# Row-group fp32 scores, unrolled layers and a fused expert stage in a two-layer transformer kernel

### What is the reference?

```python
# x: (16, 256, 128) fp32
x = x + LN(attn1(LN(x)))          # 16 heads of 8 channels; softmax over the 256 tokens of a batch element
x = x + LN(ffn(LN(x)))
# attn1(u) = softmax(q k^T * 128**-0.5) v @ w_o.T + b_o + u,  q, k, v = split(u @ w_qkv.T + b_qkv)
# ffn(u):  y = LN(u + mha(u)) * g1 + be1     # 4 heads of 32; attends over the 16 batch elements
#          e = argmax(y @ Wg.T)              # one of 8 experts per token
#          z = LN(y + relu(y @ W1[e] + b1[e]) @ W2[e] + b2[e]) * g2 + be2
```

### Which lines change?

Layer 1 keeps q and k in fp32. A head's 8 channels lie in one of four groups of 32 rows; three heads share a group, and a masked copy of the keys (`km`, made on GpSimd) keeps the one wanted. The score products read 24 to 27 rows of one row group; neighbouring heads of the order lie in different groups. The three-way splits and the stacking DMAs go; the maxima stay one fp32 row, brought in by DMA as before. Layers 1 and 2 are unrolled. Expert weights and a blank sorted list (all of it, rows of 144 numbers with the token's number in one) are written during layer 1. The last tiles are sorted in chunks of four. In the expert stage the hidden layer comes out transposed (four products of 128 columns), so its transposes go; its bias is folded into a maximum and a bias row of the output product. The two closing normalisations run in groups of up to four tiles, a few tiles behind the products, and each tile is added onto the output in DRAM by an indirect DMA with addition, onto layer 1's result, which was stored there.

```diff
+        def place(h):
+
+            return (0, 32 * (h % 4), h // 4) if h < 12 else (1, 32 * (h % 4), 0)
+
...
+        def keys(b, h, rows, cols):
+            tile, at, i = place(h)
+            m = b % SLOTS
+            return km[at:at + rows, m, i, cols] if tile == 0 else kraw[at:at + rows, m, 1, cols]
+
...
+        def queries(b, h, rows, cols):
+            tile, at, _ = place(h)
+            return q[at:at + rows, b % SLOTS, tile, cols]
 
...
+            def scores_for_max(b, n):
+
+                h = n ^ 2
+                if n == 0:
+                    pe.wait_ge(S["q_ok"], 2 * b + 2)
+                    pe.wait_ge(S["k_ok"], b + 1)
+                    pe.wait_ge(S["km_ok"], b + 1)
+                pe.wait_ge(S["a_free"], count(16 * b + n - 1))
+                depth = 24 if h < 12 else C1
                 for c in range(2):
+                    last = T.matmul(psA[:, n % 2, c * L1:(c + 1) * L1],
+                                    queries(b, h, depth, slice(c * P, (c + 1) * P)),
+                                    keys(b, h, depth, slice(0, L1)), start=True, stop=True)
+                last.then_inc(S["a_full"], 1)
+
+            def scores(b, h):
+
+                if h % HALF == 0:
+                    pe.wait_ge(S[f"mrow{h // HALF}"], 32 * (b + 1))
+                if b < LAST or h < 3:
+                    pe.wait_ge(S["b_free"], count(16 * b + h - 2))
+                elif h < 5:
+                    pe.wait_ge(S["a_free"], 16 * B1)
+                else:
+                    pe.wait_ge(S["b_free"], 16 * b + h - 4)
+                depth = 26 if h < HALF else 27
+                for c in range(2):
+                    last = T.matmul(bank_of(b, h)[:, c * L1:(c + 1) * L1],
+                                    keys(b, h, depth, slice(c * P, (c + 1) * P)), queries(b, h, depth, slice(0, L1)),
                                     start=True, stop=True)
...
-            def scores_for_max(b, m, g):
-
-                if g == 0:
-                    if isinstance(b, int) and b == 2:
-                        pe.wait_ge(S["zeroed2"], 2)
-                    pe.wait_ge(S[f"stack{m // 2}"], count(stack_count(b, m)))
-                for c in range(2):
-                    pe.wait_ge(S["a_free"], count(16 * b + 2 * g + c - 1))
-                    for j in range(2):
-                        h = 2 * g + j
-                        last = T.matmul(psA[:, c, j * L1:(j + 1) * L1], qs[0:MAX_ROW, h, m, c * P:(c + 1) * P],
-                                        ks[0:MAX_ROW, h, m, :], start=True, stop=True)
-                    last.then_inc(S["a_full"], 1)
...
-            def scores(b, m, h):
-
-                if h % HALF == 0:
-                    pe.wait_ge(S[f"mrow{h // HALF}"], count(16 * (b + 1)))
-                pe.wait_ge(S["b_free"], count(16 * b + (0, -2, -1)[h] if h < 3 else 16 * b + h - 2))
-                for c in range(2):
-                    last = T.matmul(psB[:, h % 3, c * L1:(c + 1) * L1], ks[:, h, m, c * P:(c + 1) * P],
-                                    qs[:, h, m, :], start=True, stop=True)
                 last.then_inc(S["b_full"], 1)
...
-            pipeline(pe, iteration)
+            for i in range(LAST + 3):
+                iteration(i)
...
-            def last_parts(b, m):
-                pool.wait_ge(S["p2_ok"], count(b + 1))
-                G.tensor_tensor(parts[:, m // 2, 2, :, m % 2, :], rest[:, :, :], parts[:, m // 2, 1, :, m % 2, :],
-                                ALU.subtract).then_inc(S["p3_ok"], 1)
...
-            def split_max(b, hf):
-
-                src = nmax[:, :, hf * HALF:(hf + 1) * HALF]
-                n = 3 * (2 * b + hf)
-                pool.wait_ge(S["a_free"], count(16 * b + 8 * hf + 8))
-                if not isinstance(b, int) or b + hf > 0:
-                    bank, before = max_use(b, 0) if hf else max_use(b - 1, 1)
-                    pool.wait_ge(S[f"full{bank}"], count(before + 1))
-                    pool.sem_inc(S["passed"])
-                G.tensor_copy(mparts[:, :, 0, :], src).then_inc(S["split_step"], 1)
-                pool.wait_ge(S["split_step"], count(n + 1))
-                G.tensor_tensor(nmr[:, :, :], src, mparts[:, :, 0, :], ALU.subtract).then_inc(S["split_step"], 1)
-                pool.wait_ge(S["split_step"], count(n + 2))
-                pool.sem_inc(S["passed"])
-                G.tensor_copy(mparts[:, :, 1, :], nmr[:, :, :]).then_inc(S["split_step"], 1)
-                pool.wait_ge(S["split_step"], count(n + 3))
-                G.tensor_tensor(mparts[:, :, 2, :], nmr[:, :, :], mparts[:, :, 1, :],
-                                ALU.subtract).then_inc(S["mp_ok"], 1)
+            def spread(b):
+
+                pool.wait_ge(S["k_ok"], b + 1)
+                pool.wait_ge(S["b_full"], count(16 * (b - SLOTS + 1)))
+                G.tensor_tensor(km[:, b % SLOTS, :, :],
+                                kraw[:, b % SLOTS, 0, :].unsqueeze(1).broadcast_to([P, 3, L1]),
+                                rows_of[:, :].unsqueeze(2).broadcast_to([P, 3, L1]), ALU.mult).then_inc(S["km_ok"], 1)
...
+            def fill(e):
+
+                act.wait_ge(S["blank_ok"], 1)
+                lo, hi = e * REGION, (e + 1) * REGION if e < NE else LAST_ROW
+                rows = blank[:, e:e + 1, :].broadcast_to([P, NT + 1, YROW]) if e < NE else blank[:, NE:, :]
+                act.dma_start(y_sorted[lo:hi, :].rearrange("(m p) d -> p m d", p=P), rows).then_inc(blanked, 16)
...
+                if 1 <= i <= 5:
+                    for to, source in loads[2 * i - 2:2 * i]:
+                        act.dma_start(to, source, allow_slow_non_contiguous=True).then_inc(loaded, 16)
+                if 6 <= i <= 6 + NE:
+                    fill(i - 6)
+                iteration(i)
...
+            def max_rows(b, hf):
+                bank, before = turns[("max", b, hf)]
+                sp.wait_ge(S[f"free{bank}"], before + 1)
+                for k in range(2):
+                    tile, row = ((0, 24), (0, 25), (0, 26), (1, 24))[2 * hf + k]
+                    sp.dma_start(q[row:P:32, b % SLOTS, tile, :],
+                                 mT[4 * k:4 * k + 4, hf, :]).then_inc(S[f"mrow{hf}"], 16)
...
 LAST_ROW = NE * REGION + (NS - NT) * P
+YROW = P + 16
+NPAD = NE + NS - NT
 CHUNK = 8
-SORT_AT = {16: 0, 17: 1, 20: 2}
-SEND_AT = {17: (0, 0), 18: (0, 4), 19: (1, 0), 20: (1, 4), 21: (2, 0), 22: (2, 4)}
+CHUNKS = ((0, 8), (8, 8), (16, 8), (24, 4), (28, 4))
+SORT_AT = {12: 0, 16: 1, 20: 2, 22: 3}
+SEND_AT = {13: (0, 0, 2), 14: (0, 2, 2), 15: (0, 4, 2), 16: (0, 6, 2), 17: (1, 0, 2), 18: (1, 2, 2), 19: (1, 4, 2),
+           20: (1, 6, 2), 21: (2, 0, 2), 22: (2, 2, 6), 23: (3, 0, 4)}
...
-            def run(eng):
-                for t in range(8):
-                    iteration(t, t)
-                with eng.Fori(0, 2) as four:
-                    for r in range(4):
-                        iteration(four * 4 + (8 + r), r)
-                for t in range(16, NSTEP + 8):
+            def run():
+                for t in range(NSTEP + 8):
...
-            send(NT // CHUNK - 1, 0)
-            send(NT // CHUNK - 1, 4)
...
+            def hidden(t):
+                pe.wait_ge(S["yT_ok"], t + 1)
+                pe.wait_ge(S["own_ok"], t + 1)
+                if t >= 3:
+                    pe.wait_ge(S["h_ok"], t - 2)
+                for f in range(NF):
+                    last = T.matmul(psH[t % 3][:, f * P:(f + 1) * P], own[:, t % 3, f * P:(f + 1) * P],
+                                    yT[:, t % 3, :], start=True, stop=True)
+                last.then_inc(S["h_full"], 1)
...
+            def output(t):
+                g = group(t)
+                k = t - FIRST[g]
+                e = pe.value_load(w2_i[0:1, t:t + 1], min_val=0, max_val=(NE - 1) * P)
+                pe.wait_ge(S["h_ok"], t + 1)
+                if k == 0 and g >= 2:
+                    pe.wait_ge(S["z0_ok"], g - 1)
+                to = psO[g % 2][:, k * P:(k + 1) * P]
+                T.matmul(to, w["top"][:, :], w["b2p"][:, bass.ds(e, P)], start=True, stop=False)
+                for f in range(NF):
+                    last = T.matmul(to, hT[:, t % 3, f, :], w["w2"][:, f, bass.ds(e, P)], start=False,
+                                    stop=(f == NF - 1))
+                last.then_inc(S["o_full"], 1)
...
+            def relu(t):
+
+                e = dve.value_load(b1_i[0:1, t:t + 1], min_val=0, max_val=(NE - 1) * NF)
+                dve.wait_ge(S["h_full"], t + 1)
+                if t >= 3:
+                    dve.wait_ge(S["o_full"], t - 2)
+                V.tensor_tensor(hT[:, t % 3, :, :], psH[t % 3][:, :].rearrange("p (f n) -> p f n", f=NF),
+                                w["nb1T"][:, bass.ds(e, NF)].unsqueeze(2).broadcast_to([P, NF, P]),
+                                ALU.max).then_inc(S["h_ok"], 1)
+
...
+            def summed(g):
+                n = SIZES[g]
+                dve.wait_ge(S["o_full"], ends(g))
+                if g >= 2:
```

(292 more changed lines are left out.)

1191 lines of the change are left out of this document (528 added, 663 removed).

### Where does the old version spend its time?

One profiled execution on the slowest core, in us unless ns is written; L12 is line 12 of the kernel. 1 busy time (PEld: TensorE's weight loads), 2 busy tenths in 40 slices (PEclk: granted clock), 3 DMA queues, 4 the chain that ended last, 5 costly groups with the idle time before them and its releaser, 6 DMA issues. The chain is left out here.

```text
span 830.9 us, 15393 instructions
## 1 busy us (share of the span) xinstructions
PE 507.3 (61%) x4194; PEld 366.9 (44%) x4194; DVE 476.9 (57%) x1279; ACT 398.6 (48%) x992; POOL 321.8 (39%) x680
## 2 busy tenths in 40 slices
PE   3236892947839286475595488898752399992000
PEld 2113561625526164243353377777642177771000
DVE  3334681845728266164472378787956366662675
ACT  6103571735617255244374188888720166661244
POOL 5402241433505234042033426777777200004884
PEclk9656996978959789688798599999965599996555
DMA  1427224051331504514200740000001211111121
GB/s 41 49 27 173 43 37 55 11 69 16 51 39 22 64 12 51 74 19 57 28 16 21 227 139 1 2 1 0 11 29 53 59 54 57 55 47 38 51 73 54
DMA packets 43222, 40.05 MB, mean 48 GB/s; under 512 B 4888, under 2 KB 37920, under 8 KB 43168
## 3 DMA queue, kind: packets, MB, share of 16 engines
q1 hardware_dynamic: 35504, 32.65, 22.0%
q0 software_dynamic: 2048, 4.20, 1.8%
q10 hardware_dynamic: 5616, 2.56, 1.0%
HBM read 16.59 MB, written 7.73 MB: 29 GB/s over the span
## 5 line engine op out<-in xcount | busy, mean ns | idle before, releaser
L371 DVE TENSOR_REDUCE nmax<-psA 128x2 f32<-128x512 f32 x256 | 163.1, 683 | 163.1 <-PE psA L204 161.9
L459 ACT ACTIVATE pr<-psB 128x512 f32<-128x512 f32 x256 | 137.3, 593 | 135.1 <-PE psB L214 134.0
L214 PE MATMUL psB<-qs,ks 128*128 128x256 bf16 x512 | 85.4, 292 | 107.6 <-DMA qs<-mT 106.6
L204 PE MATMUL psA<-ks,qs 96*128 96x256 bf16 x512 | 93.6, 299 | 40.3 <-DVE nmax L371 20.7
L214 PEld LDWEIGHTS psB<-qs,ks 128*128 128x128 bf16 x512 | 49.0, 104 | 124.6 <-DMA qs<-mT 108.9
L204 PEld LDWEIGHTS psA<-ks,qs 96*128 96x128 bf16 x512 | 47.9, 104 | 67.6 <-DVE nmax L371 39.7
L1556 POOL DMA_INDIRECT moe<-moe_sorted,back_i x32 | 33.5, 1048 | 110.5 <-DMA moe_sorted<-os 101.9
L225 PE MATMUL psO<-pr,v 128*32 128x256 f32 x1024 | 71.8, 400 | 0.7 <-ACT osb L446 0.7
L523 POOL TENSOR_SCALAR ve<-mv 128x2 f32<-128x2 f32 x32 | 7.5, 234 | 159.1 <-DVE mv L332 154.5
L558 POOL CAST mparts<-nmax 128x16 bf16<-128x16 f32 x32 | 6.3, 196 | 124.3 <-DVE nmax L371 115.9
L1143 ACT ACTIVATE prob<-psS,nbias 128x128 f32<-128x128 f32 x128 | 45.5, 381 | 10.2 <-DVE nbias L949 10.1
(11 more groups left out here) (187 smaller groups left out, 1196.2 us busy)
## 6 DMA issues: line engine op xcount, KB each, us to landing
qs<-parts SPq DMA_DIRECT2D x48, 128.0 KB
ks<-parts SPq DMA_DIRECT2D x48, 128.0 KB
ys<-y_sorted SPq DMA_DIRECT2D x39, 64.0 KB, 1.7
moe_sorted<-os ACTq DMA_DIRECT2D x39, 64.0 KB, 1.5
xin<-x SPq DMA_DIRECT2D x16, 128.0 KB, 2.1
x_all<-x SPq DMA_DIRECT2D x1, 2048.0 KB, 8.9
xs<-x_all SPq DMA_DIRECT2D x16, 128.0 KB
e_first<-W SPq DMA_DIRECT2D x1, 2048.0 KB, 9.5
```

The lines of the kernel that those rows point to most:

```text
L204: last = T.matmul(psA[:, c, j * L1:(j + 1) * L1], qs[0:MAX_ROW, h, m, c * P:(c + 1) * P], ks[0:MAX_ROW, h, m, :], start=True, stop=True)
L214: last = T.matmul(psB[:, h % 3, c * L1:(c + 1) * L1], ks[:, h, m, c * P:(c + 1) * P], qs[:, h, m, :], start=True, stop=True)
L371: V.tensor_reduce(nmax[:, c, 2 * g:2 * g + 2], psA[:, c, :].rearrange("p (h m) -> p h m", h=2), AX.X, ALU.max, negate=True).then_inc(S["a_ ...
L459: A.activation(pr[:, h % PRING, :, :].rearrange("p c l -> p (c l)"), psB[:, h % 3, :], ACT.Exp, scale=SCALE1).then_inc(S["b_free"], 1)
```

### How fast was the old version?

| | us |
|---|---|
| time, median of 3 runs (lowest to highest) | 842.28 (837.88 to 845.31) |
| span of the profiled execution | 830.9 |
| ready for layer 1's loop | 0 to 66 |
| layer 1, its loop | 66 to 430 |
| layer 1's last pieces, loads for layer 2 | 430 to 476 |
| layer 2, 16 steps | 476 to 612 |
| end of the sort, sending | 612 to 654 |
| experts, 39 tiles | 654 to 753 |
| gathers and closing normalisations | 753 to 831 |

### What happened to the run time?

Change in run time: -16.1%.

The changed kernel took 705.1 us (median of 4 runs, 704.0 to 705.5), the kernel before 840.1 us beside it: a ratio of 0.8386, 95% interval 0.8326 to 0.8446. That is 0.1 us beyond the upper end of the forecast range.

What follows compares the result with a forecast made beforehand. The prediction took VectorE's maxima with two banks to bound layer 1's loop and TensorE the fused expert stage. Its terms gave 842 less about 195, or 645 us; it chose 638 us as likeliest, several being cautious, range 580 to 705.

Steps and rivals of the forecast that it cites:

- Layer 1's wait: Layer 1's loop: TensorE waits 106.6 us, 6.7 per element, for the maxima's DMA sharing a queue with stacking DMAs; this goes.
- Row groups: Layer 1's score products: fp32 products in different row groups run side by side, as cheap as bf16, like column groups.
- the rival way out: Layer 1: row-group products don't overlap, 27.5 us per element, kernel near 945 us; chance of slower by over 1%: 0.04.
- Element time: Layer 1's loop: VectorE's 0.68 us maxima with two banks set some 18.5 us per element, 296 us, 68 less.
- The start: Start of the kernel: loses about 30 of its 66 us, as there are no stacks.
- Hand-over to layer 2: Between layer 1's loop and layer 2: loses about 15 of 46 us.
- Layer 2: Layer 2 itself: becomes about 6 us shorter.
- End of the sort: Before the experts: about 14 us less, with four tiles sent, not eight.
- Experts: Experts and closing, 99 and 78 us, fused: 115 us, 62 less; TensorE busiest with some 85 us of work.
- The drain: End of the fused expert stage: waits and a drain included in the expected 115 us, given no size of its own.
- All six terms: Savings: loop 68 us, start about 30, hand-over about 15, layer 2 about 6, sort's end about 14, experts and closing 62.

### Why was the prediction right in its direction and its main mechanisms, and short on the sizes?

**The main cause.** The kernel went from 840.1 to 705.1 us mainly because of two waits that it no longer has. Layer 1's loop shrank from 380.0 to 319.7 us because the DMA that brings the row maxima no longer waits behind twelve stacking DMAs of 128 KB; in the old loop TensorE waited 106.6 us for it. The start shrank from 64.1 to 44.9 us, in part because the first scores no longer wait for these DMAs. With only these DMAs made small in the kernel before, which leaves out nearly all of the stacked data, the first product for the maxima came at 33.8 us and not at 52.8, start and loop fell by 131.7 us and the kernel from 842.7 to 705.8 us, about as far as with the whole change; the rewritten loop is 54.1 us longer than the loop of that run. And the stage of experts and closing normalisations shrank from 174.6 to 121.5 us because the closing work runs beside the products: with the same instructions put off until the products were done, the stage took 173.4 us and the kernel 760.7 us.

**Layer 1's wait: right.** The prediction put 106.6 us of the loop down to the maxima's DMA sharing a queue with the stacking DMAs. After the change the group waits 0.7 us for it. With small stacking DMAs the old loop fell by 114.4 us, more than the wait itself, and its granted clock rose from 0.83 to 0.96: behind one wait of 16.5 us (191.7 to 195.2 us) the clock was 0.51, ahead of it (164.6 to 174.8 us) 1.00. Behind stacking DMAs of its own queue the small DMA cost TensorE 16.5 us; beside the 2.4 MB writes of the blank sorted list on ScalarE's queue an element was about 1.3 to 2.1 us longer (20.0 to 20.8 against 18.7 us, with the maxima taken over half the keys). No run took the small DMA out of the shared queue with the stacking data left whole, so the order in the queue and the bytes themselves are not told apart.

**Row groups: right.** The prediction expected products of different row groups to run side by side like those of column groups. In the trace of before, four fp32 instructions with weights of 128 rows and 128 columns advance the engine by 0.87 us, from 205.49 to the next group:

```profile
206.36 0.60 PE L214 MATMUL psB<-qs,ks 128*128 128x256 bf16 x4
```

Sixteen of 32 columns each took 1.07 us. In the changed kernel sixteen of four row groups took 1.10 us; with neighbouring heads in one row group they ran one by one, sixteen in 7.1 us, and the kernel took 1526.5 us. So the rival way out, products that don't overlap, was a real one. Its price of 945 us was too low: it counted 0.215 us for each instruction, and there they took 0.44 us. At the 0.215 us, about a quarter of the 0.87 us for four, sixteen would take 16 x 0.215 us = 3.4 us; the 1.10 us measured with 24 to 27 rows and 256 columns is 3.1 times less.

**Element time: 20.0 us where 18.5 was forecast.** The prediction named the right limit, VectorE holding two banks of maxima, but sized it too small. With the maxima taken over half the keys, which shortens VectorE's hold on a bank from 688 to 422 ns (mean of one reduction), elements took 18.5 to 18.7 us where nothing else was in the way. In those 20.0 us the score products take 10.4 us (eight times sixteen, in turn about 1.10 and 1.42 to 1.65), where bf16 had taken 7.0 us (eight times 0.87). The writes of the blank list, which the prediction left out, hold the later elements: with the shorter maxima and these writes moved behind the loop it took 293.9 us, with the shorter maxima alone 305.2 us. The loop gave 60 us where 68 were forecast.

**The start: 19 us where 30 were forecast.** The first product for the maxima comes at 18.8 us and not 52.8, 34 us earlier, but the pass over the first element's sixteen heads then takes 26.1 us, not 11.3. The prediction had no term for this pass. The granted clock is no part of the difference: it was 0.50 from 52.8 to 64.1 us before and 0.53 from 18.8 to 44.9 us after. The work is: TensorE was busy for 9.1 us there before, with 33 instructions, and is now for 24.5 us, with 85. Eight fp32 instructions of two heads advance it by 2.0 us, and projections stand between them, as the changed kernel's window and timeline show:

```profile
20.00:50.00 30.00, 28.40 (x108) 18.35 (x108) 15.68 (x40) 3.49 (x9) 7.18 (x14) 0.51 0.00 1
```

```profile
25.30 2.08 PE L208 MATMUL psA<-km,q 24*128 24x256 f32 x8
27.31 2.08 PE L182 MATMUL misc<-xnT,wqk 128*128 128x256 f32 x4
```

**Hand-over to layer 2: 2 us where 15 were forecast.** The stretch of 46 us that the prediction started from still held the end of the last element; its scores ran to 444.1 us. The hand-over proper was 25.0 us, and its chain (normalise, add, copy into layer 2's layout, change of block) was not touched.

**Layer 2: 10 us longer where 6 less were forecast.** The change put two indirect DMAs that send sorted rows into each of steps 13 to 15, ahead of the scale that VectorE waits for there, up to 3.4 us. With these sends moved to later steps the steps took 4.3 us less and the rest of layer 2 took 3.2 us more. So most of the loss stays open; in the last steps ScalarE waits 5.0 us for a releaser that the trace only calls remote.

**End of the sort: 3.5 us less where 14 were forecast.** The prediction counted four tiles left to send, not eight. In the traces 25 sends fell into this stage before; after, from 540 us on, GpSimd still made sixteen, one every 1.27 us. Nor do the sends end the stage any more: the last starts at 568.9 us, but the 64 instructions that make the experts' new bias row run on TensorE, with gaps, until 576.9 us, VectorE's sum for that row ends at 578.2 us, and the first sorted rows are loaded at 579.5 us. From the last send's start to the first turned tile it takes 12.6 us, before 6.5. The changed kernel's groups in that window:

```profile
L1324 POOL DMA_INDIRECT y_sorted<-y_all,slot_i x16 | 15.6, 973 | 19.7 <-issue 19.7
L966 PE MATMUL psS<-e_w,e_b1T 128*1 128x128 f32 x64 | 11.8, 355 | 5.5 <-issue 5.5
```

**Experts: 53 us less where 62 were forecast.** TensorE's work of some 85 us was right (87.9 us in a stretch of 96.1 us, 2.46 us per tile). The drain was not: the last groups' steps pass between VectorE and ScalarE, and the last additions follow one every 1.86 us, 25.4 us in all. The work taken out (transposes, stores, gathers) gave about nothing net: with the closing work put off, the products took about 10 us less than before, from the first turned tile on, and the closing work about 9 us more than its 78 us.

**The sum.** All six terms were too favourable in the traces, by 8, 11, 13, 16, 10 and 9 us, 67 us together. The terms add up to 195 us, which takes 842 us to 647 and not 645; going below that to 638 us, because "several of these are cautious", was the wrong way.

### What carries over to other kernels?

Where an engine waits for a tiny DMA, look at what its queue was given just before: making the large transfers in that queue small was worth as much here (842.7 to 705.8 us, in a run that left most of their data out) as rewriting the whole kernel. A stage that follows another and uses other engines was worth more overlapped than trimmed: 53 us against about nothing. For fp32 products over few rows, put neighbours of the order into different row groups (sixteen instructions took 1.10 us so, 7.1 us in one row group), and give each group a bank that the reader frees in time (where it did not, sixteen took 1.42 to 1.65 us).

### What did the runs show that was not expected?

- TensorE was counted as busy for all of 1126.1 us, with score products that read one row group at a time, and its granted clock was 0.50 to 0.52 from 200 us on; the same products spread over four row groups had 0.97 in the loop. Before about 160 us the clock row of that run reads 1.00, though its instructions take as long; this stays open.
- Eight DMAs of 2.4 MB and one of 0.5 MB, issued one after the other, held ScalarE's queue for 63.9 us; issued one per element each took 0.4 us of it.
- The rewritten loop is slower than the old one without its wait: 319.7 us with fp32 row groups, 265.6 us with bf16 parts and small stacking DMAs. A kernel with the old products and the stacking data brought another way was not tried.
